# Last unit's selection, join, gate and experts in two halves of 128 tokens, with six ring banks in place of five and one

## The diff under test

The last unit alone is treated in halves of 128 tokens. Its scores are ordered so that selects 0 to 7 serve the first tile of tokens and 8 to 15 the second. Its join, gate and experts are each listed twice, once for each half: the first join stands beside unit 6's experts, the second beside the first half's experts. An expert round of the last unit now takes one expert's four chunks of the hidden width with 128 columns each, where it took two chunks with 256 columns each, so there are again 16 rounds with 512 columns of PSUM; the second half's output is summed in psO. In the gate's scaling, GpSimd and ScalarE each take four experts of a half. The output of the last unit is stored in two parts. The bank "misc" joins the ring, which then has six banks, and the small turns and projections of every unit take banks in turn. Places and lags are set anew in all parts of the program, the loop too.

```diff
-RING = 5
+RING = 6
...
+def in_halves(x):
+    return x.is_unit(NU - 1)
+def tiles(x, i):
+    return (i,) if in_halves(x) else range(T)
+def tokens(x, i):
+    return slice(i * P, (i + 1) * P) if in_halves(x) else slice(0, U)
+def row(x, r):
+    g, k = r // 8, r % 8
+    return (8 * (g % 2) + 2 * (k % 4) + k // 4, g // 2) if in_halves(x) else (head(g, k // 2), k % 2)
...
+def half_experts(x, half):
+    first, steps = half * E, []
+    for n in range(E + 2):
+        steps += ([("expert_w1", x, first + n)] * (n < E) + [("expert_down", x, first + n - 2)] * (n >= 2)
+                  + [("expert_w3", x, first + n)] * (n < E))
+    return steps + [("ffn_out", x, half), ("ffn_norm", x, half)]
+def half_join(x, half):
+    return [(name, x, half) for name in JOINS]
...
-TURN_LAG = 4
-LAG = 26
+TURN_LAG = 7
+LAG = 27
...
-EXPERT_FRONT = ((0, 0, 0, 0, 1, 2, 3, 4, 5, 6, 7, 7, 8, 9, 10, 12, 12, 13, 14, 16, 16, 17, 17, 18, 20, 21, 22, 23, 24, 25, 26, 27, 28, 30, 31, 31), (5, 6, 7, 8, 9, 10, 11, 12, 13, 14, 15, 16, 16, 18, 20, 23, 23, 23, 23, 23, 27, 28, 29, 31, 31))
-TAIL_FRONT = ((0, 1, 3, 6, 14), (10,))
-SELECT_FRONT = ((0, 4, 7, 13), ())
+EXPERT_FRONT = ((0, 0, 0, 0, 0, 1, 2, 3, 4, 5, 6, 7, 7, 8, 9, 10, 12, 12, 13, 14, 16, 16, 17, 17, 18, 20, 21, 22, 23, 24, 25, 26, 27, 28, 30, 31, 31), (5, 6, 7, 8, 9, 10, 11, 12, 13, 14, 15, 16, 16, 18, 20, 23, 23, 23, 23, 23, 27, 28, 29, 31, 31))
+TAIL_FRONT = ((0, 1, 3, 5, 13), (9,))
+SELECT_FRONT = ((0, 6, 7, 13), ())
...
-FIRST = ((24, 40, 40, 43, 49), (26, 41, 41, 45, 45))
-SELECT_LATE = ((56, 56, 58, 58, 58), (54, 55, 55, 55, 59, 60))
-TAIL_MIDDLE = ((1, 3, 5, 6), (0, 4, 5, 9, 12, 14, 16, 19))
+FIRST = ((21, 39, 39, 42, 48), (26, 41, 41, 45, 45))
+SELECT_LATE = ((56, 56, 58, 58, 58), (54, 55, 55, 57, 61, 62))
...
-END_TAIL = (0, 3, 5, 8, 11, 14, 16, 20, 28)
-END_SELECT = ((1, 2, 4, 6, 9, 13, 14, 17, 20, 21), (34, 37, 40, 43, 45, 48, 51, 57, 60, 63, 66, 69, 72, 75, 78, 81))
-END_VALUE = ((5, 7, 16, 26), (46, 59, 71, 80))
-END_FIRST = (29, 31, 31, 31, 31)
-END_JOIN = ((29, 31, 35, 38, 41, 44, 44, 47, 51), (82, 85, 88, 91, 94, 97, 100, 100, 101))
-END_EXPERTS = (0, 53, 103)
+END_TAIL = (0, 3, 6, 9, 12, 15, 15, 20, 28)
+END_SELECT = ((0, 3, 7, 10, 12, 16, 16, 21, 25, 25), (34, 36, 39, 39, 42, 44, 47, 50, 60, 65, 65, 69, 71, 78, 84, 84))
+END_VALUE = ((12, 13, 17, 26), (46, 58, 76, 107))
+END_FIRST = (22, 32, 32, 34, 34)
+END_JOIN = ((27, 32, 33, 36, 40, 42, 42, 47, 51), (60, 65, 67, 69, 73, 76, 76, 76, 80), (108, 110, 112, 114, 116, 119, 121, 124, 125))
+END_EXPERTS = (0, 52, 102, 135)
...
-        *(spread(experts(at(5 + n), 0, NEXP), range(END_EXPERTS[n], END_EXPERTS[n] + NEXP)) for n in range(3)),
+        *(spread(experts(at(5 + n), 0, NEXP), range(END_EXPERTS[n], END_EXPERTS[n] + NEXP)) for n in range(2)),
+        *(spread(half_experts(last, n), range(END_EXPERTS[2 + n], END_EXPERTS[2 + n] + 3 * E + 2)) for n in range(2)),
...
-        spread(named(last, *JOINS), END_JOIN[1]))
+        *(spread(half_join(last, n), END_JOIN[1 + n]) for n in range(2)))
...
-MISC_READ = {
-    "tail_flip": ("on_done", lambda x, i: x.nth()),
...
+    "gate_turn": (E // 2, "xeT_done", lambda x, i, n: x.nth(turned_banks(x) * i + n, E // 2)),
+    "tail_flip": (1, "on_done", lambda x, i, n: x.nth()),
...
+def turned_banks(x):
+    return E // 4 if in_halves(x) else E // 2
...
+        last_xe = pool_mem[:, 0:T * E * P].rearrange("p (t e d) -> p t e d", t=T, e=E)
+        last_xeT = KS[:, 0:H // 2, :].rearrange("p h n -> p (h n)").bitcast(F32).rearrange("p (e q) -> p e q", e=E)
+        def scaled(x):
+            return (last_xe, last_xeT) if in_halves(x) else (xe, xeT)
...
-        psF, psO, misc = bank[RING:]
+        psF, psO = bank[RING:]
...
+                                h, t = row(x, tile)
...
+                        if in_halves(x):
+                            if i == 2:
+                                te.wait_ge(s["oct_copied"], x.nth())
+                            for k in range(8):
+                                h, t = row(x, 8 * i + k)
+                                j, c = k % 4, (i % 2) * U + t * P
+                                last = mm(psO[32 * j:32 * j + 32, c:c + P], VcU[:, h, :], WcT[:, k * P:(k + 1) * P],
+                                          start=(k < 4), stop=(k >= 4))
...
+                        for n in range(turned_banks(x)):
+                            if in_halves(x) and n == 1:
+                                te.wait_ge(s["xe1_done"], x.nth(i))
                             dst = bank_in_turn(place, name, x, i, n)
-                            for e in range(2):
-                                for t in range(T):
-                                    c = (e * T + t) * P
-                                    last = turn(dst[:, c:c + P], xe[:, t, 2 * n + e, :], ident[:, :])
+                            for k in range(4):
+                                e, t = (4 * n + k, i) if in_halves(x) else (2 * n + k // T, k % T)
+                                last = turn(dst[:, k * P:(k + 1) * P], scaled(x)[0][:, t, e, :], ident[:, :])
                             last.then_inc(s["xe_turned"], 1)
...
                     elif name in ("expert_w1", "expert_w3"):
-                        e, c2 = i // 2, i % 2
-                        w, src, done = ((w1, x2T[:, x.par, :], "h1_ready") if name == "expert_w1"
-                                        else (w3, xeT[:, e, :], "h3_ready"))
-                        if i == 0:
+                        half, e, many = (i // E, i % E, FC) if in_halves(x) else (0, i // 2, 2)
+                        first = 0 if in_halves(x) else i % 2 * many
+                        here = tokens(x, half)
+                        w, src, done = ((w1, x2T[:, x.par, here], "h1_ready") if name == "expert_w1"
+                                        else (w3, scaled(x)[1][:, e, here], "h3_ready"))
+                        if in_halves(x) and e == 0:
+                            te.wait_ge(s["xeT_done"], x.nth(turned_banks(x) * half + turned_banks(x) - 1, E // 2))
+                        elif i == 0:
                             te.wait_ge(s["xeT_done"], x.nth(E // 2 - 1, E // 2))
                         dst = bank_in_turn(place, name, x, i)
-                        for k in range(2):
-                            c = (2 * c2 + k) * P
-                            last = mm(dst[:, k * U:(k + 1) * U], w[:, e, c:c + P], src, start=True, stop=True)
+                        for k in range(many):
+                            n = 2 * U // many
+                            c = (first + k) * P
+                            last = mm(dst[:, k * n:(k + 1) * n], w[:, e, c:c + P], src, start=True, stop=True)
                         last.then_inc(s[done], 1)
                     elif name == "expert_down":
-                        e, c2 = i // 2, i % 2
                         te.wait_ge(s["hidden_done"], x.nth(i, NF))
-                        for k in range(2):
-                            last = mm(psF[:, 0:U], w2[:, e, 2 * c2 + k, :], hh[:, i % 2, k * U:(k + 1) * U],
-                                      start=(i == 0 and k == 0), stop=(i == NF - 1 and k == 1))
+                        if in_halves(x):
+                            half, e = i // E, i % E
+                            if i == 0:
+                                te.wait_ge(s["yT_done"], x.unit())
+                            for k in range(FC):
+                                last = mm((psF, psO)[half][:, 0:P], w2[:, e, k, :], hh[:, i % 2, k * P:(k + 1) * P],
+                                          start=(e == 0 and k == 0), stop=(e == E - 1 and k == FC - 1))
+                        else:
+                            e, c2 = i // 2, i % 2
+                            for k in range(2):
+                                last = mm(psF[:, 0:U], w2[:, e, 2 * c2 + k, :], hh[:, i % 2, k * U:(k + 1) * U],
+                                          start=(i == 0 and k == 0), stop=(i == NF - 1 and k == 1))
                         last.then_inc(s["down_done"], 1)
...
+                        t, some = (i, range(E // 2, E)) if in_halves(x) else (1, range(E))
+                        for e in some:
+                            last = nc.scalar.activation(scaled(x)[0][:, t, e, :], x2[:, x.par, t, :], ACT.Identity, scale=comb[:, t, e:e + 1])
...
+                        copy(yT[:, tokens(x, i)], (psF, psO)[i][:, 0:P if in_halves(x) else U]).then_inc(s["yT_done"], 1)
...
+                        many = E // 2 if in_halves(x) else E
+                        tt(scaled(x)[0][:, i, 0:many, :], x2[:, x.par, i, :].unsqueeze(1).to_broadcast([P, many, P]),
+                           comb[:, i, 0:many].unsqueeze(2).to_broadcast([P, many, P]), ALU.mult).then_inc(s["xe_done"], 1)
```

More of the change, by code:

```diff
@@ L329, in ring_places @@
         places.append(start)
-        start += banks_filled(name)
+        start += banks_filled(name, x)
     return places, start
@@ L494, in ring_held @@
             if before:
```

(94 more changed lines are left out.)

203 lines of the change are left out of this document (101 added, 102 removed).

## What the kernel has to compute

```python
# self attention, residual, two layer norms ("tail" steps end it)
scores = jnp.einsum('bhqd,bhkd->bhqk', q, k) / math.sqrt(Hd)
attn = jax.nn.softmax(scores, axis=-1)
...
# cross attention ("select", then "join")
scores = jnp.einsum('bhsd,bhnd->bhsn', Q, K) / SCALE
topk_scores, topk_indices = jax.lax.top_k(scores, 32)
sparse_weights = jax.nn.softmax(topk_scores, axis=-1)
...
return context @ Wo.T + bo
...
# experts ("gate", then "expert_w1", "expert_w3", "expert_down")
logits = xt @ wg
topv, topi = jax.lax.top_k(jax.nn.softmax(logits, axis=-1), 2)
topv = topv / topv.sum(axis=-1, keepdims=True)
comb = jnp.zeros((T, E), dtype=x.dtype).at[jnp.arange(T)[:, None], topi].set(topv)
for e in range(E):
    h = jax.nn.silu(xt @ w1[e]) * (xt @ w3[e])      # hidden width 512
    out = out + comb[:, e:e + 1] * (h @ w2[e])
...
x = _layernorm(x + ..., axis=-1)   # after each of the three parts
```

## Baseline

| what | value |
|---|---|
| time, median of 3 runs | 888.72 us (888.18 to 893.7) |
| the profiled execution | 895.1 us, span 892.7 us, granted clock 0.922 |
| PE busy | 714.8 us (80%) |
| PEld (weight loads) busy | 493.7 us (55%) |
| DVE busy | 686.5 us (77%) |
| ACT busy | 470.6 us (53%) |
| POOL busy | 313.2 us (35%) |
| chain that ended last, by engine | DVE 49%, PE 29%, issue 8%, ACT 6%, DMA 4%, POOL 4% |

### Its profile

One profiled execution on the slowest core, in us unless ns is written; L12 is line 12 of the kernel. 1 busy time (PEld: TensorE's weight loads), 2 busy tenths in 40 slices (PEclk: granted clock), 3 DMA queues, 4 the chain that ended last, 5 costly groups with the idle time before them and its releaser, 6 DMA issues.

```text
span 892.7 us, 15439 instructions
## 1 busy us (share of the span) xinstructions
PE 714.8 (80%) x4590; PEld 493.7 (55%) x4590; DVE 686.5 (77%) x3925; ACT 470.6 (53%) x922; POOL 313.2 (35%) x302
## 2 busy tenths in 40 slices
PE   3698543688789878988788878988898778699796
PEld 2144221345566456755565556745665457588685
DVE  4676399689967998789967998699968995995200
ACT  3076522267355853486346844585448636655643
POOL 6001215021432355341523363332524145433353
PEclk9589756679999999999999999999999999989999
DMA  5600446200010116000010135000010001000000
GB/s 168 153 3 8 159 183 172 47 9 2 0 36 2 32 60 160 1 15 1 2 35 3 31 94 126 2 13 1 11 28 8 1 1 36 1 8 1 6 1 6
DMA packets 24589, 36.25 MB, mean 41 GB/s; under 512 B 2687, under 2 KB 22067, under 8 KB 22323
## 3 DMA queue, kind: packets, MB, share of 16 engines
q1 hardware_dynamic: 23787, 28.98, 12.7%
q10 hardware_dynamic: 720, 6.30, 1.8%
HBM read 25.45 MB, written 9.62 MB: 39 GB/s over the span
## 4 chain that ended last, share of the span: by engine, by line
DVE 49%; PE 29%; issue 8%; ACT 6%; DMA 4%; POOL 4%; SPq 1%; DVEq 0%; POOLq 0%; ACTq 0%
DVE Sc L1172 21%; PE bank L794 12%; DVE top_next L1177 10%; PE bank L800 5%; DVE top_first_sb L1157 4%; DVE nmax L1117 4%; PE bank L670 4%; DVE Ec L1184 2%; DVE yT L1088 1%; POOL hh L1049 1%; PE bank L686 1%; PE bank L750 1%; POOL rstd L974 1%; DVE stats L1078 1%; ACT xe_mem L815 1%
## 5 line engine op out<-in xcount | busy, mean ns | idle before, releaser
L1049 POOL TENSOR_TENSOR hh<-xe_mem 128x512 f32<-128x512 f32 x128 | 164.8, 1288 | 285.4 <-ACT xe_mem L815 273.9
L1117 DVE TENSOR_REDUCE nmax<-bank 128x1 f32<-128x512 f32 x256 | 163.9, 684 | 50.3 <-PE bank L670 49.7
L1172 DVE MATCH_REPLACE8 Sc<-top_next,Sc 128x77 f32<-128x77 f32 x768 | 161.0, 223 | 0.0
L800 PE MATMUL bank<-hh,w_sb 128*128 128x256 f32 x512 | 135.2, 387 | 20.4 <-POOL hh L1049 20.4
L815 ACT ACTIVATE xe_mem<-bank 128x512 f32<-128x512 f32 x128 | 76.3, 596 | 142.1 <-PE bank L794 142.1
L794 PE MATMUL bank<-x2T,w_sb 128*128 128x256 f32 x512 | 136.6, 390 | 1.4 <-ACT xeT L815 1.4
L794 PE MATMUL bank<-xeT,w_sb 128*128 128x256 f32 x512 | 135.9, 389 | 0.4 <-DVE nmax L1117 0.4
L800 PEld LDWEIGHTS bank<-hh,w_sb 128*128 128x128 f32 x512 | 94.8, 192 | 42.7 <-POOL hh L1049 28.0
L867 ACT ACTIVATE pool_mem<-bank 128x512 f32<-128x512 f32 x192 | 104.2, 639 | 25.1 <-PE bank L686 24.7
L1177 DVE MAX8 top_next<-Sc 128x8 f32<-128x77 f32 x768 | 116.2, 224 | 0.0
L670 PE MATMUL bank<-KS,QS 96*128 96x512 bf16 x256 | 102.4, 435 | 14.0 <-DMA QS<-parts_q 10.5
(11 more groups left out here) (135 smaller groups left out, 923.2 us busy)
## 6 DMA issues: line engine op xcount, KB each, us to landing
w_sb<-in_w ACTq DMA_DIRECT2D x3, 2048.0 KB, 12.8
parts_k<-kq_p SPq DMA_DIRECT2D x12, 384.0 KB, 2.7
KS<-parts_k SPq DMA_DIRECT2D x24, 192.0 KB
QS<-parts_q SPq DMA_DIRECT2D x24, 192.0 KB
pool_mem<-parts_qc SPq DMA_DIRECT2D x21, 192.0 KB
parts_q<-kq_p SPq DMA_DIRECT2D x12, 128.0 KB, 1.8
parts_qc<-qc_p SPq DMA_DIRECT2D x24, 64.0 KB, 1.6
pool_mem<-in_x SPq DMA_DIRECT2D x4, 256.0 KB, 2.9
```

What stands on the lines that cost most here:

```text
L800: last = mm(psF[:, 0:U], w2[:, e, 2 * c2 + k, :], hh[:, i % 2, k * U:(k + 1) * U], start=(i == 0 and k == 0), stop=(i == NF - 1 and k == 1))
L1049: tt(hh[:, i % 2, :], sg[:, i % 2, :], h3s[:, i % 2, :], ALU.mult).then_inc(s["hidden_done"], 1)
L1117: v.tensor_reduce(nmax[:, g, j, t:t + 1], ring[place % RING][:, :], AX.X, ALU.max, negate=True).then_inc(s["maxed"], 1)
L1172: v.match_replace(tile, top, tile, TAKEN).then_inc(s["select_step"], 1)
```

## Measured

Run time went down by 0.88%.

| | kernel before | changed kernel |
|---|---|---|
| median | 893.83 us (20 executions) | 884.10 us (20 executions) |
| ratio to before | | 0.9912, 95% interval 0.9888 to 0.9936 |
| span of the profiled execution | 892.7 us | 881.1 us |
| granted clock in it | 0.922 | 0.910 |

By the ratio the kernel takes 0.88% less, 7.9 us of 893.83. The medians lie 9.7 us apart; the text goes by the ratio. A repeat on another chip gave 0.9925 (0.9893 to 0.9958).

The account below looks back on a forecast made before the run. Bound first by VectorE's selection until about 813 us, then by TensorE: 7.9 us to win, less some 3 us for both gates, leaves 5 us; ring and places add about 1 us, giving 882.5 us, range 875 to 890.

Parts of the forecast that it names:

- the split of the sum: Whole kernel: the gain divides into 5 us from halves and about 1 us from sixth bank and new places.
- ring and places: Whole kernel: the sixth ring bank and new places in the loop give about 1 us, but may go either way.
- The idle time that halves can fill: TensorE around unit 7's gate: 4.7 us idle from 820 to 840 us, 0.7 us more before the experts, could be won.
- slow turns: Unit 7's gate: its 16 turns take 3.22 us against 1.76 us in a busy stretch, 1.5 us to win.
- the final norm: Last 18 us, final sum and norm: TensorE idles 7.15 us; half as many elements should save about 1 us.
- the experts cost the same: Last unit's experts: twice the weight loads with 128 columns, 0.11 us each, half of 256 columns' time; no added TensorE cost.
- The second gate: Last unit: a further table load of 1.28 us and a stall like 1.22 us; some 3 us extra for both gates.
- The rival way of the prediction: Experts 10% slower on 41 us, 1 us more per middle unit: about 893 us; no chance of its own given.

## Review

### Why the total came out as forecast while its parts did not

**The main cause.** The forecast was 882.5 us from a base of 888.72 us, 6.2 us or 0.7% less. The kernel became 0.88% faster (ratio 0.9912, 0.9888 to 0.9936), 7.9 us of 893.83 us. Most of it comes from the sixth bank in the ring of PSUM banks, in which the small turns and projections take their turn too, and not from the halves. With this ring put alone into the kernel before, the time was 0.9937 of the time before (0.9913 to 0.9960), 5.6 us less. With the changed kernel left as it is but for a ring of five banks, it was 0.9974, against 0.9925 for the changed kernel on the same chip. So it is the sixth bank that gives, and not only that the small turns leave a bank of their own. And with the last unit whole again and all else as changed, it was 0.9943: 5.1 of the 7.9 us stay. The step that failed is the split of the sum: it gave about 5 us to the halves and about 1 us to ring and places. By the ratios, ring and places give about 5 us and the halves 1.6 to 2.8 us. That the total came near the forecast is luck, as the two errors cancel. The base of 888.72 us, from three executions, was low as well: the median of 20 is 893.83 us.

**The idle time that halves can fill: refilled.** The prediction counted 5.4 us of TensorE's idle time around the last gate, 1.5 us of slow turns there, and 1 us in the final norm. Of the 5.4 us, 1.22 us is TensorE's wait before unit 6's last down step, which halves cannot fill: it is 1.22 us in the changed kernel too, at 819.83 us. The hole from unit 6's last expert matmul to unit 7's first went from 7.8 us to 0.7 plus 3.2 us, so 3.9 us came back, and the end after the last expert matmul went from 6.0 to 4.7 us, 1.3 us. In this trace unit 6's stage also became 3.1 us shorter, 49.4 for 52.5 us. Its first three steps had the lower clock in the kernel before (0.81 of full speed between 780 and 800 us), which cost 2.3 us, and had it not in the changed one.

**Against it stand 8.2 us more in unit 7's expert stages, 51.5 us for 43.3 us.** The parts, from the timeline:

- The second half's first three steps ran at the lower clock, 1.70, 1.70 and 1.36 us in place of 0.89 us each: 2.1 us. This is not a fixed cost of the halves. In the three other traces of kernels with halves (the changed kernel once more, with old lags and places, and with a ring of five) the second half started at the full clock, 0.90 us for its first step.
- The last down step of the first half waits for GpSimd's product: it starts 1.6 us late (idle 1.40 us by the row). A stage in halves is filled and drained twice.
- 48 steps of eight matmuls take 0.894 us each in place of 0.864 us with four: 1.4 us. The prediction said that the experts cost the same, from four matmuls that passed in 0.44 us. 3% more per step was below what that row can show.
- The last group's selection turn and values (2.1 us) and the join's small matmuls (0.9 us) now stand among the experts of the first half: 3.0 us. They stood in unit 6's stage before; this is moved, not added.

These are 8.1 of the 8.2 us. On the 3% per step: a matmul of 128 columns starts 111.7 ns after the one before at full clock (0.894 us for eight), more than half of the 216 ns of 256 columns; at the lower clock it is 213 ns (1.70 us for eight), less than twice 111.7 ns and half of the 428 ns of 256 columns there (1.71 us for four, from 784.98 to 786.69 us in the kernel before). The Trainium skill, "TensorE: Matmul & The Clock Gate", section "Wait — 56ns, not 53.3ns?", says that each matmul carries a small fixed cost that shows only at the full clock; by that rule halved columns cost more per element at full clock and not at the lower one, and the trace agrees.

**The second gate: more than forecast.** The prediction set 3 us for both gates of the last unit beyond the old one, a stall before a down step included. In this trace the 3.2 us between the two expert stages and the 1.6 us of stall before it make 4.8 us. Its table load of 1.28 us is in the trace, from 843.45 us, and lies in the chain of waits that leads from the gate to the second half's experts.

**Ring and places: the term that was mis-sized.** Set at 1 us either way, they are worth 5.1 us by the ratio of the kernel with the last unit whole. The ring of six alone gave 0.9937, the new places alone 0.9987 (0.9964 to 1.0010). On top of the ring the new places show nothing in the measured times: 0.9943 with them and 0.9937 without them where the last unit is whole, 0.9912 and 0.9925 with them and 0.9913 without them where it is in halves.

The traces show where the sixth bank's gain lies: ahead of the loop's four units. Unit 0's experts end at 278.9 to 281.8 us in all five traces with six banks, at 287.3 us in the kernel before, and at 283.7 and 285.1 us in the two others with five. With the ring of six alone VectorE is busy up to there as long as before, 215.1 for 216.3 us, but idle for 63.9 us in place of 71.0 us. Its waits for scores are 22.6 us in place of 26.1 us of that; which bank's release the sixth bank spares there was not tried. In the loop no such order is seen: its four units took 389.5 to 397.1 us with six banks and 393.6 to 401.6 us with five, and the same changed kernel took 389.8 us at a clock of 0.98 and 397.1 us at 0.95.

Whether bank and places work together is not shown. When 137 executions of all kernels are brought to one granted clock by a fitted line, both at once are worth 9.2 us (895.4 less 886.2 us), the bank alone 4.0 and the places alone 1.2 us, 5.2 us in sum. This rests on the fit, and the measured times do not have it. What the traces show is that the new places want banks. With the changed kernel's places, halves and merged turns but only five banks, four units of the loop took 401.6 us at a clock of 0.97; with six it was 389.8 us at 0.98. TensorE then waits 14 rather than 26 times for a bank that ScalarE has yet to empty, and VectorE 24.4 rather than 33.6 us for scores. But the kernel before waits for scores only 23.5 us in its loop, and the second trace of the changed kernel 29.5 us, so no gain over the kernel before can be read from these waits.

**The clock in the loop.** Of 32 executions of the changed kernel 15 took 890 us or more, at granted clocks of 0.893 to 0.904; the rest 879 to 886 us at 0.906 to 0.921. One trace of each kind shows where: up to unit 0's experts they are 0.5 us apart, and in the four units of the loop 7.3 us, 397.1 for 389.8 us. The loop of the kernel before took 393.6 us at a clock of 0.99, so the loop's lead of 3.8 us in one trace is a loss of 3.5 us in the other. Why the clock falls in some executions and not in others was not found; it is the same program.

**What stays open.** By the measured ratios the halves are worth 0.18 to 0.31% (1.6 to 2.8 us), with old lags and places 0.24% (0.9913 for 0.9937), by the fit 1.1 us with a standard error of 0.7, by one pair of traces 0.8 us. From unit 6's first expert matmul to the end the four traces with the last unit whole took 109.3 to 110.3 us, each with about 2 us at the lower clock after a gate; the four with halves took 106.8 and 107.1 us without such a stretch, and 109.5 and 110.5 us with one. The intervals of the ratios, 0.9888 to 0.9936 and 0.9915 to 0.9972, overlap; that halves give something is likely, not shown. Which single place or lag wants the sixth bank was not tried. The rival way of the prediction, 893 us because small turns have to wait in the ring and loads don't hide, did not happen, though both effects exist: 1.4 us in the experts, and, with a ring of five that holds the small turns, a loop 8 us longer than before.

### To carry to other kernels

A hole on the last engine's path is worth its length only if the work put into it costs nothing extra: here the 3.9 us of hole that came back stand against a second drain (1.6 us) and 3% longer steps (1.4 us), and in one trace of four a second start at the low clock (2.1 us). So fill, drain and clock belong in the sum for each stage that is split. When a change bundles a local rewrite with a resource that every stage uses, such as one more bank in the ring, price the resource on its own, and run it on its own: here it was set at about 1 us with the new places and gave 5.6 us alone. And before judging a stretch by two traces, compare its granted clock, as the same program took 389.8 and 397.1 us for the same work.

### What was not expected of the hardware

The same kernel has two groups of times, about 884 and 891 us, that differ in TensorE's granted clock in the loop (0.98 and 0.95), although TensorE is busy for 338 of 390 us there. Less clock does not cost in proportion: the loop with old places took 389.5 us at full clock and 396.1 us at 0.97, that is 6.6 us for 11.9 us of missing clock (3% of 396.1 us). That TensorE is not what the others wait for in part of that time would explain it, but was not tested.
